# Expert blocks on SyncE's queue, and another order for VectorE's small work and the first loads, in a mixture-of-experts layer

## The diff under test

SyncE loads each group's own expert from group 2 on with direct DMAs, as soon as the slot's part is free. The constants at L65 become 0 to 7, so the indirect load of a group's first tile is out of bounds where that tile is the group's own expert's, and each tile now has its own two indirect loads, with one semaphore for each part. In the shared expert VectorE's small pieces (conjugate products, places, weights, carry, norms, statistics, tables) stand at other feature blocks, partly between the accumulations of the down product. SyncE's first loads stand in another order, with `AINV` on a semaphore of its own. GpSimd does `inv(7)` before `scatter(6)`.

```diff
-    f[:, 20:28] = np.array([0, 1, -1, -1, -1, -1, -1, -1])
+    f[:, 20:28] = np.arange(8)
@@ tensor: dn(q), and the same for gate/up with d_lgu
-            if i:
-                pe.wait_ge(d_ldn, 16 * (8 * j + i))
-            else:
-                pe.wait_ge(d_pdn[j % 2], 16 * (j // 2 + 1))
+            pe.wait_ge(d_ldn, 16 * (q + 1))
@@ vector
-                if fm == 2:
-                    places(c)
-                if fm == 3:
-                    weights(c)
-                if c < 7 and 1 <= fm <= 4:
-                    conj_products(c + 1, (fm - 1) // 2, (fm - 1) % 2)
-                if c < 7 and fm == 4:
-                    carry(c + 1)
-                if c < 6 and fm == 5:
-                    norms1(c + 2, 0, 1)
-                if c < 6 and fm == 6:
-                    norms1(c + 2, 1, 2)
-                if c < 6 and fm == 7:
-                    norms1(c + 2, 2, 4)
...
+                if c < 6:
+                    if fm == 1:
+                        conj_products(c + 1, 0, 0)
+                    if fm == 2:
+                        places(c)
+                    if fm == 3:
+                        conj_products(c + 1, 0, 1)
+                    if fm == 4:
+                        weights(c)
+                    if fm == 5:
+                        conj_products(c + 1, 1, 0)
+                    if fm == 6:
+                        conj_products(c + 1, 1, 1)
+                    if fm == 7:
+                        carry(c + 1)
+                elif c == 6:
...
             for tl in range(4):
...
+                if c < 6 and tl < 3:
+                    norms1(c + 2, (0, 2, 3)[tl], (2, 3, 4)[tl])
+                if c == 6 and tl < 2:
+                    stats2(7, 2 + tl, 3 + tl)
+                if c == 6 and tl == 2:
+                    norms2(7)
@@ gpsimd
+        def load(part, q):
+            j = q // NG
+            at = j % 2 * SLOT
+            if part == 0:
+                if q % NG == 0:
+                    p.wait_ge(d_rgu[j % 2], 16 * (j // 2 + 1 + j % 2))
+                dst, src, landed = RING[:, at:at + 16384], wgu_d, d_lgu
+            else:
+                if q % NG == 0:
+                    p.wait_ge(d_rdn[j % 2], 16 * (j // 2 + 1))
+                dst, src, landed = RING[:, at + 16384:at + SLOT], wdn_d, d_ldn
...
             p.wait_ge(q_gu, 2 * (q + 1))
-            if i < NG - 1:
-                load(0, q + 1, d_lgu)
-            elif j + 2 < NE:
-                load(0, q + 1 + NG, d_pgu[j % 2])
+            if q + 1 < NQ:
+                load(0, q + 1)
...
             if q:
                 p.wait_ge(q_dn, q)
-            if i:
-                load(1, q, d_ldn)
-            elif 1 <= j < NE - 1:
-                load(1, q + NG, d_pdn[(j + 1) % 2])
+                load(1, q)
@@ sync
+        weights_in(0)
         sp.dma_start(out=CE, in_=cst_d["ce"][:, :]).then_inc(d_cc, 16)
         sp.dma_start(out=CO, in_=cst_d["co"][:, :]).then_inc(d_cc, 16)
-        for j in range(6):
+        for j in range(1, 6):
             weights_in(j)
-        for nm, dst in (("ainv", AINV), ("ident", IDENT), ("tri", TRI), ("fconst", FC), ("ids", IDS)):
+        for nm, dst in (("ident", IDENT), ("tri", TRI), ("fconst", FC), ("ids", IDS)):
             sp.dma_start(out=dst[:, :], in_=cst_d[nm][:, :]).then_inc(d_cr, 16)
+        for j in range(6, 12):
+            weights_in(j)
         for i in range(4):
             tile_in(i)
-        for j in range(6, 12):
-            weights_in(j)
+        sp.dma_start(out=AINV[:, :], in_=cst_d["ainv"][:, :]).then_inc(d_ainv, 16)
...
+        sp.wait_ge(d_cast, 16 * 18)
+        for j in range(2, NE):
+            sp.wait_ge(q_gu, 2 * NG * (j - 1))
+            expert_in(j, GATE, wgu_d[j * 128:(j + 1) * 128, :], d_rgu[j % 2])
+            sp.wait_ge(q_dn, NG * (j - 1))
+            expert_in(j, DOWN, wdn_d[j * 128:(j + 1) * 128, :], d_rdn[j % 2])
```

More of the change, by code:

```diff
@@ L193, in _build @@
     d_cr = sem("d_cr")
+    d_ainv = sem("d_ainv")
     d_wst = [sem(f"d_wst{i}") for i in range(6)]
@@ L203, in _build @@
     d_xs = sem("d_xs")
[L204 to L207, removed]
+    d_rgu = [sem("d_rgu0"), sem("d_rgu1")]
+    d_rdn = [sem("d_rdn0"), sem("d_rdn1")]
     d_lgu = sem("d_lgu")
@@ L427, in tensor @@
         forward_matrices()
-        pe.wait_ge(d_cr, 80)
+        pe.wait_ge(d_cr, 64)
         for tt in range(4):
@@ L431, in tensor @@
         spectra(0)
+        pe.wait_ge(d_ainv, 16)
         inverse_and_transposes(0)
@@ L446, in tensor @@
                 gate_up(c, fm)
-                if fm == 1:
+                if fm == (1 if c < 7 else 0):
                     positions(c)
@@ L481, in dn @@
                 pe.wait_ge(dve_pos, 8)
-            j, i = q // NG, q % NG
-            if i:
-                pe.wait_ge(d_ldn, 16 * (8 * j + i))
-            else:
-                pe.wait_ge(d_pdn[j % 2], 16 * (j // 2 + 1))
+            pe.wait_ge(d_ldn, 16 * (q + 1))
             for dh in range(2):
@@ L495, in tensor @@
             pe.wait_ge(q_xt, q + 1)
-            j, i = q // NG, q % NG
-            if i:
-                pe.wait_ge(d_lgu, 16 * (8 * j + i))
-            else:
-                pe.wait_ge(d_pgu[j % 2], 16 * (j // 2 + 1))
+            pe.wait_ge(d_lgu, 16 * (q + 1))
             for h in range(2):
@@ L703, in inv, with stats2 @@
                 event(v.tensor_tensor(xa, xa, e_, OP.add), dve_inv, i + 1)
-        def stats2(c):
-            for tt in range(4):
+        def stats2(c, first, last):
+            for tt in range(first, last):
                 i = c * 4 + tt
@@ L995, in vector @@
                   dve_wf, j + 1)
-        v.wait_ge(d_cr, 80)
+        v.wait_ge(d_cr, 64)
         own(v.tensor_copy(OFF[:, 0:8], FC[:, 8:16]))
@@ L1011, in vector @@
         inv(0)
-        stats2(0)
+        stats2(0, 0, 4)
         for c in range(NCH):
-            norms2(c)
+            if c < 7:
+                norms2(c)
             if c < 6:
@@ L1041, in vector @@
-                if c < 6 and fm == 7:
-                    norms1(c + 2, 2, 4)
[L1043 to L1054, removed]
+                if c < 6:
[14 more added lines that the diff above has]
+                elif c == 6:
+                    if fm < 4:
+                        conj_products(7, fm // 2, fm % 2)
+                    if fm == 4:
+                        places(6)
+                    if fm == 5:
+                        inv(7)
+                    if fm == 6:
+                        weights(6)
+                    if fm == 7:
+                        carry(7)
+                        stats2(7, 0, 2)
+                else:
+                    if fm == 1:
+                        places(7)
+                    if fm == 2:
+                        tables_a()
+                    if fm == 3:
+                        weights(7)
+                    if fm == 4:
+                        tables_b()
+                    if fm == 5:
+                        tables_c()
+                    if fm == 6:
+                        tables_d()
@@ L1059, in vector @@
                 event(v.tensor_tensor(xt(i), xt(i), PAIR[tl % 2][:, :], OP.add), dve_acc, i + 1)
+                if c < 6 and tl < 3:
[4 more added lines that the diff above has]
+                    norms2(7)
             if c < 6:
                 inv(c + 1)
-                stats2(c + 1)
+                stats2(c + 1, 0, 4)
         def copy_x(q):
@@ L1169, in gpsimd @@
         own(p.memset(XLN2[:, 0:ROW], 0.0))
-        p.wait_ge(d_cr, 80)
+        p.wait_ge(d_cr, 64)
         after()
@@ L1185, in gpsimd @@
         for c in range(NCH):
-            rstd(1, c)
+            if c < 7:
+                rstd(1, c)
             if c < 6:
@@ L1191, in gpsimd @@
             softmax(c)
-            scatter(c)
             if c == 6:
                 inv(7)
+                rstd(1, 7)
+            scatter(c)
             if c < 6:
@@ L1208, in gather @@
                                  ).then_inc(d_xg[q % 8], 16)
-        def load(part, q, s):
-            at = q // NG % 2 * SLOT
-            dst, src = ((RING[:, at:at + 16384], wgu_d), (RING[:, at + 16384:at + SLOT], wdn_d))[part]
+        def load(part, q):
[5 more added lines that the diff above has]
+                dst, src, landed = RING[:, at:at + 16384], wgu_d, d_lgu
+            else:
+                if q % NG == 0:
+                    p.wait_ge(d_rdn[j % 2], 16 * (j // 2 + 1))
+                dst, src, landed = RING[:, at + 16384:at + SLOT], wdn_d, d_ldn
             p.indirect_dma_start(out=dst, out_offset=None, in_=src[:, :],
                                  in_offset=bass.IndirectOffsetOnAxis(ap=EVT[:, q:q + 1], axis=0),
-                                 bounds_check=last, oob_is_err=False).then_inc(s, 16)
+                                 bounds_check=last, oob_is_err=False).then_inc(landed, 16)
         def add_rows(q):
@@ L1235, in gpsimd @@
         p.wait_ge(dve_evt, 1)
-        p.wait_ge(d_ring0, 32)
-        load(0, 0, d_pgu[0])
```

(34 more changed lines are left out.)

## What the kernel has to compute

```python
x = x + attn(layernorm(x))     # q,k,v = x @ W.T; FFT of each row; cumsum over rows of fk*fv;
                               # times conj(fq); inverse FFT, real part
x = x + ffn(layernorm(x))      # FFN below; D = F = 1024, 8 experts, 2 of them for each row

shared = silu(xf @ sw_gate) * (xf @ sw_up) @ sw_down
gate = softmax(xf @ gate_w);  topw, topi = top_k(gate, 2);  topw = topw / (topw.sum() + 1e-20)
h = einsum('td,edf->etf', xf, ew_gate);  u = einsum('td,edf->etf', xf, ew_up)
y = einsum('etf,efd->etd', silu(h) * u, ew_down)
out = shared + einsum('td,te->td', y, w)       # w holds topw at topi, else 0
```

## The kernel as it stood

| | |
|---|---|
| time, median of 3 runs | 1825.23 us (1822.85 to 1835.99) |
| profiled execution, own time | 1807.43 us |
| its span (slowest core) | 1805.9 us, cores 1785.7 to 1805.9 |
| busy PE / DVE / ACT / POOL | 1661.1 / 722.7 / 513.2 / 623.4 us |
| chain that ended last | PE 75%, DMA 9%, issue 8%, DVE 5% |
| 0 to 90 us: PE busy, DMA | 54.8 us, 93 and 100% |
| 135 to 900 us (chunks): PE busy | 725.3 us |
| 900 to 1806 us (mostly routed): PE busy | 841.2 us |
| direct load of an expert's 4,096 KB, issue to landing | 17.0 us |

### Profiler output for the unedited kernel

How to read it: one execution, slowest core, us unless ns; L and a number is a source line. 1 busy time by engine, 2 the same in 40 slices (tenths; PEclk the granted TensorE clock), 3 DMA queues, 4 the chain that set the end, 5 groups by cost and what they waited for, 6 DMA issues and landing times.

```text
span 1805.9 us, 25113 instructions; the slowest of 8 cores (1785.7 to 1805.9 us)
## 1 busy us (share of the span) xinstructions
PE 1661.1 (92%) x8912; PEld 792.7 (44%) x8912; DVE 722.7 (40%) x1403; ACT 513.2 (28%) x697; POOL 623.4 (35%) x506
## 2 busy tenths in 40 slices
PE   3888999998999999998889899898998999989997
PEld 1334444443444444443344344344443444444443
DVE  1647758574766757555522112121221211212221
ACT  2433323241314233241112222222222222222222
POOL 4603232404142422414324334343343434434332
PEclk9898999999999999999999899999999999999998
DMA  9943599999999999953444544635546464463333
GB/s 291 249 88 38 86 167 113 170 129 142 153 138 171 122 175 118 159 118 131 165 139 71 152 111 70 193 71 152 114 79 188 71 172 92 100 173 70 72 65 50
DMA packets 85672, 231.59 MB, mean 128 GB/s; under 512 B 25840, under 2 KB 25968, under 8 KB 83248
## 3 DMA queue, kind: packets, MB, share of 16 engines
q0 software_dynamic: 71344, 168.95, 53.6%
q1 hardware_dynamic: 14208, 61.05, 12.2%
HBM read 629.56 MB, written 122.55 MB: 416 GB/s over the span
## 4 chain that ended last, share of the span: by engine, by line
PE 75%; DMA 9%; issue 8%; DVE 5%; POOL 2%; ACT 1%; DVEq 0%; SPq 0%; POOLq 0%; ACTq 0%
PE PC L489 13%; PE PA L508 13%; PE PB L508 13%; PE PA L339 7%; PE PB L339 7%; DMA RING<-wdn,EVT 4%; PE PA L408 4%; PE PB L408 4%; PE PB L422 3%; PE PA L422 3%; DMA RING<-wgu,EVT 2%; PE PA L362 1%; PE TR L472 1%; PE TR L521 1%; PE PB L362 1%
## 5 line engine op out<-in xcount | busy, mean ns | idle before, releaser
L489 PE MATMUL PC<-RING,XLNT 128*128 128x512 bf16 x1152 | 276.1, 395 | 37.9 <-DMA RING<-wdn,EVT 37.9
L508 PE MATMUL PA<-RING,BIG 128*128 128x512 bf16 x1152 | 260.4, 379 | 13.1 <-DMA RING<-wgu,EVT 11.2
L508 PE MATMUL PB<-RING,BIG 128*128 128x512 bf16 x1152 | 260.4, 379 | 0.0
L1087 DVE TENSOR_TENSOR XLNT<-SSB,PA 128x512 bf16<-128x512 bf16 x72 | 49.6, 688 | 490.9 <-ACT SSB L636 490.9
L489 PEld LDWEIGHTS PC<-RING,XLNT 128*128 128x128 bf16 x1152 | 113.3, 101 | 170.1 <-issue 60.1
L1214 POOL DMA_INDIRECT RING<-wgu,EVT x72 | 74.0, 1028 | 323.9 <-PE PB L508 171.8
L339 PE MATMUL PA<-XLNT,RING 128*128 128x512 bf16 x768 | 180.5, 390 | 1.4 <-ACT XLNT L537 1.4
L339 PE MATMUL PB<-XLNT,RING 128*128 128x512 bf16 x768 | 179.8, 389 | 0.0
L508 PEld LDWEIGHTS PB<-RING,BIG 128*128 128x128 bf16 x1152 | 112.7, 98 | 135.9
L508 PEld LDWEIGHTS PA<-RING,BIG 128*128 128x128 bf16 x1152 | 109.5, 98 | 133.2 <-issue 14.3
L408 PE MATMUL PA<-XLNT,RING 128*128 128x512 bf16 x512 | 121.6, 393 | 22.1 <-DVE XLNT L1027 20.2
(11 more groups left out here) (169 smaller groups left out, 2064.4 us busy)
## 6 DMA issues: line engine op xcount, KB each, us to landing
RING<-x SPq DMA_DIRECT2D x32, 512.0 KB, 16.2
wgu<-ewg POOLq DMA_DIRECT2D x8, 2048.0 KB, 41.0
wgu<-ewu POOLq DMA_DIRECT2D x8, 2048.0 KB, 43.9
wdn<-ewd POOLq DMA_DIRECT2D x8, 2048.0 KB, 48.1
y<-RING SPq DMA_DIRECT2D x32, 512.0 KB, 16.0
RING<-wk SPq DMA_DIRECT2D x4, 1024.0 KB, 16.9
RING<-wv SPq DMA_DIRECT2D x4, 1024.0 KB, 21.1
RING<-wq SPq DMA_DIRECT2D x4, 1024.0 KB, 21.7
```

The lines of the kernel that those rows point to most:

```text
L489: t = pe.matmul(PC[:, dh * 512:(dh + 1) * 512], HGT[q % 2][:, k * 128:(k + 1) * 128], slot(q, DOWN + k * 1024 + dh * 512), start=(k == 0), ...
L508: t = pe.matmul(PAIR[h][:, which * 512:(which + 1) * 512], XGT[q % 2][:, k * 128:(k + 1) * 128], slot(q, (GATE, UP)[which] + k * 1024 + h ...
L1087: v.tensor_tensor(HG[q % 2][:, h * 512:(h + 1) * 512], SG[h], PAIR[h][:, 512:1024], OP.mult).then_inc(q_hu, 1)
```

## Measured

Slower: a run takes 0.59% more time than it did.

| | before | after |
|---|---|---|
| median, timed side by side, 42 runs each | 1823.14 us | 1826.55 us |
| ratio, 95% interval | | 1.0059 (1.0039 to 1.0078) |
| profiled execution's span | 1805.9 us | 1831.4 us |
| first inverse transform's first PB matmul, median of the 8 cores | 144.6 us | 136.4 us |
| from there to the last inverse transform | 679.9 us | 672.4 us |

(The five lower rows are medians over the eight cores of one profiled execution each, taken from the first and last start of the matmuls on PB at the lines of the inverse transform and of the routed gate/up product. Comparisons leave disturbed executions out, so the ratio isn't that of the two medians.) The kernel became 0.6% slower, 11 us. In these two traces the stages ahead of the routed one gained some 13 us, and the routed one lost 29 us.

The account below looks back on a forecast made before the run. TensorE, busy for 92% of the span, was taken to bound the kernel. Gains of 56 (routed stage), 10 (shared expert) and 3 us (opening) summed to 69 us: 1825 - 69 = 1756 us, range 1736 to 1790.

Parts of the forecast that it names:

- the successor as the prediction has it: Routed stage: every group of nine tiles fetches its successor's 4,096 KB gate/up block with an indirect transfer of GpSimd's.
- a gain of 56 us: Routed stage: about 66 us at stake in weight waits and slow matmuls, less about 10 us for shared DMA engines.
- the small loads are then skipped ones in a queue of their own: Routed stage: with blocks on SyncE's queue, small loads no longer stand behind them; part of the 56 us gain.
- 1.5 to 2 us a boundary left for shared engines: Routed stage: allowance for the sixteen DMA engines shared with the block while it lands, about 10 us in all.
- The slow matmuls after each wait: Routed stage: six group boundaries with about 2.8 us of slow matmuls each add 17 us to what is at stake.
- The opening: Kernel's start: two waits of 3.38 and 2.79 us for the second weight go; counted as 3 us gain.
- The fear that x would come late: Opening: x comes later and holds the first transposes, so only 3 us was counted there.
- The shared expert: Gate/up product at L408: TensorE's 20.2 us wait for VectorE about half freed, 10 us; norms take some back.

## Review

### Why the prediction was wrong

The forecast was 1756 us (1736 to 1790), 69 us faster; the kernel was measured 0.6% slower.

- **Main cause.** At the boundary between two groups of tiles (a group shares one expert) an indirect load of gate/up weights (`wgu`) that moves nothing is now issued 0.7 us after a 4,096 KB block of such weights, and TensorE needs it 3.5 us after its issue. (The block is for the group after next, not for the successor as the prediction has it, which changes none of its terms.) It lands only with the block, after 14.5 us. TensorE's waits for `wgu` rose from 13.8 to 63.3 us in the median of the cores, those for the down weights (`wdn`) fell from 32.4 to 13.0 us, and the routed stage went from 859 to 888 us. With the routed part of the change alone taken back, that stage took 858 us, and the kernel was 0.6% faster than before (ratio 0.9942, 0.9887 to 0.9997), against 0.6% slower with it.
- **The step that failed:** the prediction gave the routed stage a gain of 56 us, since "the small loads are then skipped ones in a queue of their own", with 1.5 to 2 us a boundary left for shared engines. The stage lost 29 us. What stalled them had been read off as the order in one queue, which was right for the kernel before (the small load stood behind the block there), but another queue doesn't free them. In the trace 68 packets of 32 KB and 63 empty ones were served in the same 6 us, one in turn, so each empty packet waits for one of 1.2 to 1.9 us, and the load is through only when the block is. With the blocks cut into packets of 2 KB the load landed in 5.9 us instead of 14.5 and the kernel took 1796 us instead of 1826.6. With the gate/up block in packets of 16 KB it landed in 10.2 us, 3.4 us before the block's last packet ended, though the whole kernel's time hardly moved (ratio to before 1.0029, 0.9997 to 1.0061). The Trainium skill ("DMA: Bandwidth & Descriptors", section "Queues, rings and completion order") says that each engine goes round the queues and drains a whole packet of one, typically 9 to 17 descriptors, before it switches. The trace agrees that it goes round, but its turns are shorter: one row of 32 KB of the block, then one empty row of the load, as the 68 and 63 show.
- **A step that was missing:** which load is hit, and when it is needed. Before, the first tile of a group had no small load, and the one behind the block was that of the down product, with a transpose and a gate/up product of 6.9 us ahead of it: idle time of 4 to 8 us a boundary. The change gives the first tile its own empty loads, and the one beside the block has one down product ahead of it: 11 to 12.5 us idle. Without these loads the kernel took 1796 us, 31 us less, on the same queue (it leaves out the case of a group whose first tile is another expert's).
- **The gain that was there to take** was put too high as well. Even without these loads the routed stage took 840 us, 19 us less than before and not 56: the down product's small load still stood beside the block, and TensorE waited 23.4 us for it (median of the cores).
- **The slow matmuls after each wait** were put at 2.8 us a boundary from the kernel before (16 matmuls in 6.31 us where 3.47 us is usual). The kernel after has them too (4.7 to 6.5 us, 2.0 us a boundary in the mean), as the waits that bring them stayed: the mean granted clock between 1000 and 1200 us was 0.94, and 0.96 before.
- **The opening** was put at 3 us, for two waits of 3.38 and 2.79 us at the second weight. The first inverse transform came 8 us earlier in the profile (144.6 to 136.4 us), and the opening alone measured 0.9957 (0.991 to 1.0005). All the waits for VectorE's weight sums counted, not two of them: together they fell from 31.6 to 11.5 us, against a new one of 13.5 us for the matrix `co`. The fear that x would come late was unfounded: the first spectra began at 75.7 us, and at 83.4 us before (medians of the cores).
- **The shared expert** was put at 10 us, and no run shows a gain from its new order. On the slowest core TensorE's wait of 20.2 us for VectorE in the gate/up product fell to 0.4 us, but on six other cores of the same execution TensorE waited 5.0 to 13.0 us for VectorE there on its other accumulator, and up to 32.5 us in the variants. From the first inverse transform to the first routed product the kernel after took 764.7 us, 4.9 us less than before (769.6 us). The five other profiled kernels with the same order took 774.6 to 781.9 us, and the one with the old order and the new opening 774.9 us. So the 4.9 us can't be put down to the order. The two timed ratios, 0.9942 and 0.9957, differ by some 3 us, well within their intervals. One new wait is seen in all of these profiles: the statistics and norms of the last chunk now stand ahead of the last accumulation, and the norms wait for the scatter of chunk 6, which GpSimd now issues after its inverse sums and which waits for the weights at a later feature block:

```profile
DVE XLN L713 <- DMA xs<-XLN,DEST: 12.9, 1, 12.9
```

  TensorE stood 12.3 us for it (2.4 us before). What the order would give without this wait wasn't tried. Another wait was not addressed by the new order: in one chunk VectorE's weights wait for GpSimd's power, and GpSimd's program stands ahead of issuing an expert's cast, for something that the profile doesn't name (60.88 us of idle time; 50.5 us at the same cast in the kernel before). So a product of TensorE's stands up to 15 us:

```profile
403.06 0.94 POOL L1129 DMA_DIRECT2D wgu<-ewg  x1 [60.88 <-issue]
...
405.46 6.13 POOL L1157 TENSOR_TENSOR EE<-FC,DD 128x36 f32<-128x36 f32 x1
...
411.75 0.19 DVE L842 TENSOR_REDUCE RW<-EE 128x4 f32<-128x32 f32 x1 [15.39 <-POOL EE L1157]
```

  These rows are of the kernel with packets of 2 KB (core 0, start us, us, then the operation; idle time in brackets), whose chunks are those of the kernel after. The kernel with the opening alone, and so the old order, has such a wait too (14.1 us), so it is not the new order that brings it.

### What to carry to other kernels

Moving a large transfer to another queue doesn't take it out of the way of small ones: count the small one's packets on an engine (9 here, the semaphore's included), multiply by the duration of one of the large one's, and add the time until its first packet. With packets of 16 KB that was 9 times 0.6 us and 4.4 us, an estimate of 9.8 us where 10.2 us was measured. The end of the large one is the limit, and at 32 KB that was what counted (14.5 us). So cut the large one into smaller packets, or issue it where the next small load has the most work ahead of it, and leave out loads that are known to move nothing. When a change adds even an empty load to the path of an engine, ask what else the same semaphore starts.

### What the runs showed of the hardware

- An indirect load whose 128 indices are all out of bounds still puts 8 empty packets and a semaphore on each of the 16 engines (144 in the records), 9 ns each, and while a block lasts each of them takes its turn with one of its packets: the load took 14.5 us beside packets of 32 KB, 10.2 us beside 16 KB and 5.9 us beside 2 KB.
- The landing doesn't shrink with the packet all the way: from 16 to 2 KB, an eighth, it went from 10.2 to 5.9 us only. In the records of the 2 KB kernel the load's own packets pass within 1.4 us, and 4.0 us go by between the issue and the first of them (4.4 us beside 16 KB, 6.2 us beside 32 KB).
